# One reduction piece moved by three slots, and the row scaling for the last phase moved behind the last attention unit

### Which function is being tuned?

```python
qvk = (layernorm(x) @ Wqvk).reshape(b, s, 3, H, HD)
scores = einsum('bshi,bthi->bsth', q, k)          # causal mask, divided by sqrt(512)
weights = softmax(scores, axis=2)
x = x + layernorm(einsum('bsth,bthi->bshi', weights, v).reshape(b, s, d) @ Wo)
hidden = layernorm(x) @ W1 + b1
q = hidden + quantum_phase * w_imag * sin(phases + hidden * 0.1) * 0.1
x = x + layernorm(relu(q) @ W2 + b2)
```

### What was edited?

The slots of the pieces: slot 14 has 2 in place of 3, slot 17 has 2 in place of 1. The row scaling moves from slot 14 of the last unit to slot 2 of the drain, and the four transposes of the scaled rows from drain slots 1 to 4 to drain slots 4 to 7. The PSUM banks of the last output tiles, and what is waited for before the banks are used again, change with it.

```diff
-NEXT_AT = dict(enumerate((1, 2, 2, 2, 1, 3, 1, 3, 2, 3, 1, 3, 2, 2, 1, 2, 1), 3))
+NEXT_AT = dict(enumerate((1, 2, 2, 2, 1, 3, 1, 3, 2, 3, 1, 2, 2, 2, 2, 2, 1), 3))
...
-OWN_BANK = {3: 0, 4: 1, 5: 2, 6: 3}
+OWN_BANK = {3: 0, 4: 1, 6: 0, 7: 1}
...
-    FEED_LOAD, FEED_STATS, FEED_SCALE = 0, 6, 14
-    FEED_TURN = {NS + 1 + n: n for n in range(KT)}
+    FEED_LOAD, FEED_STATS, FEED_SCALE = 0, 6, NS + 2
+    FEED_TURN = {NS + 4 + n: n for n in range(KT)}
...
-                if g == 0 and stage is DRAIN and t in OWN_BANK:
+                if g == 0 and stage is DRAIN and t in (3, 4):
                     pe.wait_ge(exp_done, NS * UNITS * BATCH)
-                    if OWN_BANK[t] >= 2:
-                        pe.wait_ge(feed.tr_lo, OWN_BANK[t] + 1)
-                elif g == 0 and stage is DRAIN and t > max(OWN_BANK):
-                    wait(pe, y_done, n + min(OWN_BANK) - t)
+                elif g == 0 and stage is DRAIN and t > 4:
+                    pe.wait_ge(y_done, n - 2)
                 elif g == 0:
                     wait(pe, y_done, n)
...
         attended = Attended(pv_done, NS * UNITS * BATCH,
-                            [turned_last, turned_last, (y_done, tiles + 4), (y_done, tiles + 5)],
-                            [(y_done, tiles + 6), (y_done, tiles + 7), (o_done, NC * UNITS * BATCH),
-                             (y_done, tiles + 8)])
+                            [turned_last, turned_last, (y_done, tiles + 7), (y_done, tiles + 8)],
+                            [(feed.tr_lo, KT), (feed.tr_lo, KT), (o_done, NC * UNITS * BATCH),
+                             (y_done, tiles + 6)])
```

### What does the profiler show before the change?

The page is one execution under the profiler, slowest core; times in us unless marked ns, Lnnn a source line. Parts: engine busy times, 40 slices in busy tenths (PEclk is TensorE's granted clock), DMA queues, the critical chain, the costliest instruction groups (busy, mean ns, idle before and its releaser), DMA issues.

```text
span 3253.6 us, 72496 instructions
## 1 busy us (share of the span) xinstructions
PE 3124.1 (96%) x30020; PEld 1831.8 (56%) x30020; DVE 2331.3 (72%) x4747; ACT 2054.9 (63%) x2453; POOL 1283.4 (39%) x586
## 2 busy tenths in 40 slices
PE   7999999999999999999999899999999999999998
PEld 3444444777777777777777644444444444444443
DVE  5655546788888888888888756666666666666665
ACT  2223333999999999999999745554555555555543
POOL 1000000999999999999999800000000000000000
PEclk9999999999999999999999899999999999999999
DMA  4564853222222222222222230000000000000000
GB/s 150 192 212 138 265 190 125 59 62 81 81 81 81 81 80 81 81 80 81 80 81 76 64 136 26 27 27 26 26 26 26 26 25 12 15 26 26 26 26 26
DMA packets 194193, 246.16 MB, mean 76 GB/s; under 512 B 16960, under 2 KB 135936, under 8 KB 191872
## 3 DMA queue, kind: packets, MB, share of 16 engines
q1 hardware_dynamic: 193920, 242.25, 23.9%
HBM read 148.87 MB, written 92.80 MB: 74 GB/s over the span
## 4 chain that ended last, share of the span: by engine, by line
PE 80%; DVE 9%; POOL 5%; ACT 3%; issue 2%; DMA 1%; SPq 0%; ACTq 0%; POOLq 0%
PE f_py L1925 20%; PE f_ph L1902 20%; PE q_pm L903 15%; PE a_acc L1305 6%; PE a_pst L1276 5%; PE a_pw L311 5%; POOL a_prob_lo L1532 4%; PE a_pwo L1258 4%; DVE u_mx L330 4%; ACT a_prob_hi L1369 2%; PE a_pst L1281 1%; ACT a_prob L1359 1%; PE a_pw L316 1%; PE f_ph L1887 1%; PE q_pt L893 1%
## 5 line engine op out<-in xcount | busy, mean ns | idle before, releaser
L1532 POOL TENSOR_TENSOR a_prob_lo<-a_prob,a_prob_hi 128x2048 f16<-128x2048 f32 (+2 forms) x448 | 1190.3, 2691 | 110.6 <-ACT a_prob_hi L1369 110.3
L330 DVE TENSOR_REDUCE u_mx<-a_pw 128x1 f32<-128x512 f32 x1184 | 745.3, 657 | 143.4 <-PE a_pw L316 83.7
L1359 ACT ACTIVATE a_prob<-a_pst,a_lift,w_exp_scale 128x1024 f32<-128x1024 f32 (+1 forms) x640 | 705.8, 1125 | 104.8 <-PE a_pst L1276 44.0
L1925 PE MATMUL f_py<-f_w,f_act 128*128 128x512 f16 x3048 | 699.4, 379 | 2.9 <-DMA f_w<-w_parts 1.5
L1369 ACT ACTIVATE a_prob_hi<-a_prob 128x2048 f16<-128x2048 f32 (+2 forms) x448 | 587.0, 1310 | 0.0
L1859 ACT ACTIVATE f_hidden_work<-f_ph,w_turn,w_fold 128x512 f32<-128x512 f32 x256 | 199.2, 778 | 598.8 <-PE f_ph L1902 598.2
L1305 PEld LDWEIGHTS a_acc<-u_vt,a_prob_hi 128*128 128x128 f16 x9216 | 423.8, 96 | 141.9 <-POOL a_prob_lo L1532 58.5
L241 POOL TENSOR_TENSOR s_ve<-s_mv,s_eps 128x4 f32<-128x4 f32 x31 | 8.8, 284 | 1237.7 <-DVE s_mv L227 1237.7
L1925 PEld LDWEIGHTS f_py<-f_w,f_act 128*128 128x128 f16 x3048 | 297.6, 98 | 350.4 <-DVE f_act L1767 4.1
L1276 PE MATMUL a_pst<-u_qp,u_kp 98*128 98x256 f16 (+1 forms) x2560 | 461.8, 262 | 30.2 <-ACT a_prob L1359 27.5
L1305 PE MATMUL a_acc<-u_vt,a_prob_hi 128*128 128x33 f16 x9216 | 448.1, 178 | 40.5 <-POOL a_prob_lo L1532 27.9
(11 more groups left out here) (197 smaller groups left out, 4069.2 us busy)
## 6 DMA issues: line engine op xcount, KB each, us to landing
qk_parts<-q_stage SPq DMA_DIRECT2D x128, 256.0 KB, 3.5
u_qp<-qk_parts SPq DMA_DIRECT2D x192, 128.0 KB, 2.9
u_kp<-qk_parts SPq DMA_DIRECT2D x192, 128.0 KB, 3.3
v_parts<-q_vstage SPq DMA_DIRECT2D x16, 1056.0 KB, 5.3
u_vt<-v_parts SPq DMA_DIRECT2D x32, 528.0 KB, 4.1
q_x<-in_L_attn_h_dram SPq DMA_DIRECT2D x16, 1024.0 KB, 9.9
q_raw<-in_L_ffn_W_dram SPq DMA_DIRECT2D x16, 1024.0 KB, 7.8
u_xr<-in_L_attn_h_dram SPq DMA_DIRECT2D x64, 256.0 KB, 3.1
```

What stands on the lines that cost most here:

```text
L330: dve.tensor_reduce(out, src[:, 0:n * len(heads)].rearrange("p (h n) -> p h n", n=n), AX_X, ALU.max).then_inc(units.released, 1)
L1359: act.activation(prob[:, k % PR, :, off:QC], pst[:, k % 2, :, off:QC], ACT.Exp, scale=exp_scale, bias=lift[:, :]).then_inc(exp_done, 1)
L1532: pool.tensor_tensor(prob_lo[:, first % HR:first % HR + steps, :, off:QC], prob[:, first % PR:first % PR + steps, :, off:QC], prob_hi[:, f ...
L1925: last = pe.matmul(py[:, t, :], act_r[:, f % AR, b, t * P:(t + 1) * P], w2_of(a, f), start=(f == 0 and j == 0), stop=(f == NF - 1 and j == ...
```

### How fast was the old version?

| | |
|---|---|
| time, median of 3 (lowest, highest) | 3253.97 us (3252.93, 3256.59) |
| the profiled execution: its own time, its span | 3255.36 us, 3253.6 us |
| TensorE matmul, busy | 3124.1 us (96%) |
| VectorE, busy | 2331.3 us (72%) |
| ScalarE, busy | 2054.9 us (63%) |
| GpSimd, busy | 1283.4 us (39%) |
| maxima pieces on VectorE (L330) | 745.3 us, 1184 of them, 657 ns each |
| lower halves on GpSimd (L1532) | 1190.3 us, 448 of them, 2691 ns each |

### What was predicted before the run?

It took TensorE's 8.4 us stop behind VectorE's scalings in the last unit as the main cost, with ScalarE and GpSimd limiting the piece's gain; 3254 - 8.5 (scaling) - 1 (piece) = 3244.5 us, range 3234 to 3250 us.

### Faster or slower?

Change in run time: -0.18%.

| | before | changed |
|---|---|---|
| time, median of 22 runs each, taken together | 3254.51 us | 3248.61 us |
| ratio, 95% interval | | 0.9982 (0.9977 to 0.9988) |
| span of the profiled execution | 3253.6 us | 3247.0 us |
| ScalarE's exponential of slot 13 in the unit of the earlier trace rows | starts 1231.68 us | starts 1231.33 us |
| TensorE takes up the attention after its long stop | 1856.57 us | 1850.01 us |

The change gives 5.9 us (3.9 to 7.5 us by the interval), and the table says where: the two executions are 0.3 us apart in the middle of the attention, 6.6 us at the restart in the last unit, 6.1 us at its last tile and 6.6 us from there to the end of the span. The last 0.5 us is a weight load that took 5.56 us in place of 6.07 us. Three of the 44 executions ran far longer (3724, 6276 and 7989 us), and the ratio leaves them out.

The account below looks back on a forecast made before the run.

Parts of the forecast that it names:

- 8.5 us for the moved scaling: Last unit, slot 14: moving the scalings wins 8.5 us, from TensorE's 8.4 us stop plus some 2 us of later gaps.
- within 0.2%: Whole kernel: outcome band of a time within 0.2% of before, chance 0.21; faster by over 0.2% had 0.74.
- the scaling is slow because it gets through only between two GpSimd instructions: Last unit, slot 14: the last two scalings, 4.3 us each, seem to get through only between GpSimd subtractions of 4.2 us.
- GpSimd's last two subtractions, 3.24 us: Behind the last unit: the moved scaling still meets these subtractions, 3.24 us, and the transposes move behind it.
- 2 us of later gaps won against 2 us of new waits for GpSimd lost: After the long stop: some 2 us of later gaps go; TensorE waits about 2 us for GpSimd's lower halves.
- no longer waits for the output tile's statistics: Behind the last unit: TensorE stops waiting for these statistics between the transposes, set against about 2 us waiting for GpSimd.
- 1 us in place of 16.4 us for the piece: Slot 14 of 31 units: TensorE's waits for maxima, 16.4 us in all, go, but only 1 us is gained.
- about that much longer: Next TensorE stop, at GpSimd, 0.48 us: coming 0.55 us earlier, TensorE waits about that much longer there.
- The way to the slower side: Slot 17, all 31 units: extra reduction, 0.69 us, delays normalisation and TensorE, losing 21 us, ending at 3266 us; slower: 0.05.

### Why was the prediction right in sign and in its main mechanism, and 3.6 us too large?

The prediction was 9.5 us, 8.5 us for the moved scaling and 1 us for the moved piece; measured were 5.9 us, 3254.51 to 3248.61 us. That is 0.18%, so it lies in the band "within 0.2%", to which the prediction gave a chance of 0.21, and not in the one above 0.2%, which it held likely at 0.74; the interval, 0.12 to 0.23%, reaches just into that one. The main cause of the gain is the scaling: in the kernel before, VectorE's four scalings of rows stood ahead of the normalisation that TensorE waits for, and were held up by GpSimd to 10.75 us. With the scaling moved and the pieces as before the kernel took 3248.48 us against 3253.88 us, with the piece moved alone 3254.12 us, the same as before.

- **That the scaling is slow because it gets through only between two GpSimd instructions** was right. Before the change one of the four lasted up to 4.31 us beside subtractions of 4.26 us; with the subtractions cut into instructions of 1.34 us, and the scaling left in its place, it lasted 1.38 us at most, the stop of TensorE fell from 8.4 to 2.8 us, and the kernel took 3248.18 us. At the end of GpSimd's last subtraction, where the change puts them, the four take 1.98 us in place of 10.75 us. That they would still meet GpSimd's last two subtractions, 3.24 us, came to 0.33 us: they start at 1859.41 us, and GpSimd is done at 1859.74 us.
- **8.5 us for the moved scaling** is the term that was mis-sized. It counted the whole stop of 8.4 us. The stop only shrank to 1.71 us, for the scaling was not all that stood ahead of the normalisation in VectorE's order: the statistics of the output tile (from 1846.32 us, when TensorE has finished its products) and the eight small steps of their root still do, up to 1849.3 us. TensorE takes up its work 6.56 us earlier. The kernel before without any scaling shows the same stop of 1.72 us and wins 5.6 us in all, the changed kernel without it 6.6 us, so by these medians no place for the scaling could have given 8.5 us.
- **2 us of later gaps won against 2 us of new waits for GpSimd lost** did not come out so: neither showed. From its restart to its last product TensorE needs 26.45 us (1850.01 to 1876.46) in place of 25.98 us (1856.57 to 1882.55), 0.5 us more, although it spends 3.4 us of that time at 1.2 GHz and spent 4.8 us before. The new wait for GpSimd was 0.16 us. That TensorE "no longer waits for the output tile's statistics" was wrong: its stops for VectorE in this stretch went from 0.62 and 0.42 us to 1.02 and 0.57 us. The chain of the changed kernel still has the statistics ahead of the products, at 1858.52, 1861.39 and 1870.82 us, and the scaling itself from 1859.50 us.
- **1 us in place of 16.4 us for the piece** had the right reason, and nothing of the 1 us was found. The stops for the maxima fell to 1.4 us, yet ScalarE, which runs without a gap from slot 13 on, kept its times to 0.01 us within the unit. That TensorE would wait "about that much longer" at GpSimd was too simple: in the unit looked at it stops 0.11 us longer there, and over the attention the waits of the weight loads grow by 9.2 us for ScalarE and GpSimd and shrink by 2.6 us for the maxima; where all of the 15 us went is not shown. With ten reductions of each unit shortened, 64.6 us less of VectorE's work, it did come out nearly so, 7.5 us less for the maxima and 6.6 us more for GpSimd, and the kernel took 3253.53 us against 3254.26 us: VectorE had slack enough.
- **The way to the slower side**, a normalisation held up in all units by the reduction in slot 17, did not happen: TensorE's waits for it in the attention stayed at 0.7 us.

What the place in the drain costs is too small for the times (the changed kernel without the scaling was 6.6 us faster than before, the changed kernel 5.9 us), but the traces agree on it. From TensorE's restart to the statistics of the last tile pass 26.48 us with the scaling in the drain, and 26.66 us with it there and the pieces as before. It is 25.61 us with the late transposes and no scaling, 25.81 us with the early transposes and no scaling, and 25.65 us with the scaling in its old slot beside the small subtractions. So the scaling, ahead of VectorE's work in the drain, gives back 0.7 to 1.0 us, and the late transposes (drain slots 4 to 7) cost nothing that shows. These are single executions of each kernel; TensorE ran for 3.3 to 3.4 us of the stretch at 1.2 GHz in all five.

### What carries over to other kernels?

An instruction that lasts as long as its neighbour on another engine is a sign of exclusion: price it by the length of the neighbour's instructions, and either move it to where the neighbour is idle or cut the neighbour's instructions; here the first alone gave 5.4 us and the second 5.7 us. A stop is worth its length only if nothing else stands in the same queue ahead of what is waited for; look at what the queue would do without the piece that you take out. And a sum of waits of 16.4 us can be worth nothing where the engines further down have no gap: compare their rows within one period before counting it.

### What did the hardware show that was not expected?

TensorE's granted clock falls in the last unit in all of these kernels. The windows of before (span, busy us of TensorE, its weight loads, VectorE, ScalarE and GpSimd with their numbers of instructions, then the granted clock, 1.00 being 2.4 GHz, and two figures of the DMA):

```profile
1850.00:1851.00 1.00, 0.00 (x0) 0.00 (x0) 1.00 (x1) 1.00 (x2) 1.00 (x1) 1.00 0.00 0
1851.00:1852.00 1.00, 0.00 (x0) 0.00 (x0) 1.00 (x1) 0.97 (x1) 1.00 (x1) 0.58 0.00 0
...
1860.00:1861.00 1.00, 1.00 (x6) 0.31 (x3) 0.00 (x0) 1.00 (x2) 0.41 (x1) 0.50 0.06 25
1861.00:1862.00 1.00, 1.00 (x8) 0.43 (x7) 0.00 (x0) 0.03 (x1) 1.00 (x1) 0.80 0.00 0
```

and of the changed kernel:

```profile
1850.00:1851.00 1.00, 0.99 (x30) 1.00 (x31) 0.52 (x1) 1.00 (x2) 1.00 (x1) 1.00 0.00 0
1851.00:1852.00 1.00, 1.00 (x23) 0.98 (x21) 0.65 (x2) 1.00 (x2) 1.00 (x1) 0.52 0.68 233
...
1853.00:1854.00 1.00, 1.00 (x17) 0.52 (x14) 0.00 (x0) 1.00 (x2) 1.00 (x1) 0.50 0.23 84
1854.00:1855.00 1.00, 1.00 (x5) 0.44 (x4) 0.00 (x0) 0.22 (x1) 1.00 (x1) 0.78 0.02 6
```

The clock goes from 2.4 to 1.2 GHz during 1851 us in both. In the kernel before TensorE had stood for about 3 us by then and went on standing, 8.4 us in all; in the changed kernel it had stood for 1.71 us and was at work again when the clock fell. At the lower clock six products of 512 columns took 1.86 us (from 1853.42 us, the clock rising again on the way), at the full one 1.30 us. A stop as short as 1.71 us was thus followed by 3.4 us at half speed, and the long one by 10.2 us, of which TensorE was at work for the last 4.8 us. It was the second fall in this unit: from 1827.2 to 1834 us the clock stood at 1.2 GHz in both kernels, behind two stops of 0.9 us each for ScalarE (1824.0 to 1826.9 us before). That the stops are what lowered the clock is not shown: no run varied them alone.
